# Other pieces with seven products instead of eight, and raw forms and weight kept in blocks of z, in an adjacency product with layer norm

**Profiler page.** How to read it: one execution, slowest core, us unless ns; L and a number is a source line. 1 busy time by engine, 2 the same in 40 slices (tenths; PEclk the granted TensorE clock), 3 DMA queues, 4 the chain that set the end, 5 groups by cost and what they waited for, 6 DMA issues and landing times.

```text
span 370.6 us, 4277 instructions
## 1 busy us (share of the span) xinstructions
PE 363.5 (98%) x1710; PEld 303.5 (82%) x1710; DVE 319.7 (86%) x360; ACT 203.5 (55%) x189; POOL 0.2 (0%) x4
## 2 busy tenths in 40 slices
PE   8999999999999999999999999999999999999993
PEld 4888888888898888888888888888889888888892
DVE  4788999989999998858999997985998998869586
ACT  5768637772736787454443597553263458654012
POOL 0000000000000000000000000000000000000000
PEclk9999999999999999999999999999999999999998
DMA  7998888578364685586634668569346458684002
GB/s 212 394 404 335 305 273 304 183 258 297 126 243 155 242 331 179 217 311 253 226 115 149 255 248 311 194 212 347 134 193 229 168 203 324 213 285 168 2 0 113
DMA packets 19667, 84.42 MB, mean 228 GB/s; under 512 B 2240, under 2 KB 3008, under 8 KB 11712
## 3 DMA queue, kind: packets, MB, share of 16 engines
q1 hardware_dynamic: 18496, 79.70, 59.7%
q10 hardware_dynamic: 1152, 4.46, 3.1%
HBM read 79.95 MB, written 4.19 MB: 227 GB/s over the span
## 4 chain that ended last, share of the span: by engine, by line
PE 98%; DVE 1%; issue 0%; DVEq 0%; ACT 0%; ACTq 0%
PE banks L745 86%; PE banks L815 5%; PE banks L779 5%; PE banks L740 1%; PE banks L875 1%; PE banks L856 0%; DVE rows_x L712 0%; DVE stats L582 0%; DVE rows_x L685 0%; DVE last_std L726 0%; DVEq L105 0%; ACT last_half_std L424 0%; DVE idle L617 0%; DVE last_moments L717 0%; DVE last_rstd L730 0%
## 5 line engine op out<-in xcount | busy, mean ns | idle before, releaser
L745 PE MATMUL banks<-adj_lo,x_hi 128*128 128x512 f32 (+1 forms) x400 | 153.1, 383 | 0.0
L745 PE MATMUL banks<-adj_hi,x_hi 128*128 128x512 f32 (+1 forms) x400 | 153.1, 383 | 0.0
L745 PE MATMUL banks<-adj_hi,x_lo 128*128 128x512 f32 (+1 forms) x400 | 153.1, 383 | 0.0
L484 DVE TENSOR_TENSOR adj_lo<-adj_raw,adj_hi 128x2048 fp32r<-128x2048 f32 x57 | 129.9, 2286 | 19.0 <-ACT adj_hi L312 15.1
L312 ACT ACTIVATE adj_hi<-adj_raw 128x2048 fp32r<-128x2048 f32 x39 | 74.4, 1914 | 39.7 <-PE banks L745 21.5
L745 PEld LDWEIGHTS banks<-adj_lo,x_hi 128*128 128x128 f32 x400 | 75.2, 188 | 14.7
L745 PEld LDWEIGHTS banks<-adj_hi,x_hi 128*128 128x128 f32 x400 | 75.2, 188 | 14.6
L745 PEld LDWEIGHTS banks<-adj_hi,x_lo 128*128 128x128 f32 x400 | 75.2, 188 | 14.6
L314 ACT ACTIVATE adj_hi<-adj_raw 128x1024 fp32r<-128x1024 f32 x20 | 21.2, 1060 | 35.9 <-PE banks L745 35.6
L320 ACT ACTIVATE adj_hi<-adj_sum 128x1536 fp32r<-128x1536 f32 x20 | 29.9, 1493 | 15.6 <-PE banks L745 15.6
L489 DVE TENSOR_TENSOR adj_lo<-adj_sum,adj_hi 128x1536 fp32r<-128x1536 f32 x20 | 35.0, 1752 | 1.2 <-ACT adj_hi L320 1.2
(11 more groups left out here) (88 smaller groups left out, 301.5 us busy)
## 6 DMA issues: line engine op xcount, KB each, us to landing
adj_raw<-adj_cols SPq DMA_DIRECT2D x59, 1024.0 KB, 4.9
rows_x<-x_rows SPq DMA_DIRECT2D x31, 256.0 KB, 5.9
z<-x_cols SPq DMA_DIRECT2D x16, 256.0 KB, 5.1
adj_raw<-adj_cols SPq DMA_DIRECT2D x12, 256.0 KB, 7.0
out<-rows_x ACTq DMA_DIRECT2D x3, 1024.0 KB, 4.2
adj_raw<-adj_cols SPq DMA_DIRECT2D x4, 512.0 KB, 8.7
out<-rows_x ACTq DMA_DIRECT2D x1, 768.0 KB, 3.3
rows_x<-x_rows ACTq DMA_DIRECT2D x2, 128.0 KB, 4.5
```

The source lines that it names most:

```text
L484: nc.vector.tensor_tensor(adj_lo[:, s, :, :], adj_raw[:, n % RAW, :, :], adj_hi[:, s, :, :].bitcast(F32), ALU.subtract).then_inc(lo_made, 1)
L745: mm = nc.tensor.matmul(ps, wp, ap[:, s, b, cols], start=(first and i == 0), stop=(last and i == 2))
```

**Starting point.**

| what | us |
|---|---|
| time, median of 3 (lowest to highest) | 372.25 (372.17 to 372.48) |
| profiled execution | 372.43 |
| its span | 370.6 |
| TensorE matmuls busy | 363.5 (98%), 1710 matmuls |
| VectorE busy | 319.7 (86%) |
| ScalarE busy | 203.5 (55%) |

**Reference program.**

```python
def reference(x, adj, L0_gnn_t, L0_gnn_weight):      # x (4096, 256), adj (4096, 4096), float32
    def _L0_gnn_ref(x, adj, t, weight):              # t (1,), weight (256, 256)
        ts = t[0]
        support = x @ weight
        return (1.0 - ts) * support + ts * (adj @ support)
    x = _layernorm(x + _L0_gnn_ref(x, adj, L0_gnn_t, L0_gnn_weight), axis=-1)
    return x
```

**Patch.** The pieces with seven products become (9, 11, 13), (5, 6, 8, 9, 11, 13), (3, 5, 6, 8, 9, 11, 13) and (3, 5, 6, 8, 9, 11) for the four pairs: 22 in place of 20, one more in pairs 2 and 3 each, and 5, 6 and 8, 9 stand side by side. The sums of a seven-product piece that follows another are formed after the low parts of the one before it, not ahead of them. `FORMED` grows from six to seven entries. To make room, the raw sums of x and the raw weight no longer have buffers of their own: the sums lie in block 3 of z and the weight in block 2 (split at piece 11 of pair 0), so the loads of transposed x into z in pair 0 begin at piece 12 instead of 10, blocks 2 and 3 wait for the splits, and the scaling of z in pair 0 comes at piece 15 instead of 14. The raw weight that the last two row tiles need is loaded a second time, into a raw adjacency buffer after piece 13 of the last pair.

```diff
--- before.py
+++ after.py
@@ -33,10 +33,10 @@
 
 SA, SB, SC = range(3)
 F4, F5, F6, F7 = range(4)
-SEVEN = ((9, 11, 13), (3, 5, 7, 9, 11, 13), (3, 5, 7, 9, 11, 13), (3, 5, 7, 9, 11))
-
-
-FORMED = (5, 7, 9, 11, 13, 3)
+SEVEN = ((9, 11, 13), (5, 6, 8, 9, 11, 13), (3, 5, 6, 8, 9, 11, 13), (3, 5, 6, 8, 9, 11))
+
+
+FORMED = (5, 6, 8, 9, 11, 13, 3)
 LATE = FORMED[-1]
 
 RAW = 3
@@ -51,8 +51,9 @@
 RSTD_AT = 6
 NORM_AT = 7
 HALF = ROW_TILES // 2
-XT_AT = (10, 6, 6, 6)
-W_LOAD_AT = 11
+XT_AT = (12, 6, 6, 6)
+W_LOAD_AT = 10
+W_AT = 11
 DRAIN = 2
 LAST = PIECES - 3
 ROWS_A, ROWS_B = slice(0, COLS // 2), slice(COLS // 2, COLS)
@@ -119,9 +120,11 @@
         adj_hi = sb("adj_hi", [P, SLOTS, BLOCKS, COLS], F32R)
         adj_lo = sb("adj_lo", [P, SLOTS, BLOCKS, COLS], F32R)
         z = sb("z", [P, BLOCKS, COLS])
-        f_raw = sb("f_raw", [P, 4, P])
+        f_raw = z[:, BLOCKS - 1, :].rearrange("p (b f) -> p b f", b=4)
         shared = adj_sum
-        w_raw = sb("w_raw", [P, HALVES * C])
+
+        w_first = z[:, BLOCKS - 2, :]
+        w_again = adj_raw[:, ((PAIRS - 1) * PIECES + LAST) % RAW, 0, :]
         w_hi = sb("w_hi", [P, HALVES * C], F32R)
         w_lo = sb("w_lo", [P, HALVES * C], F32R)
         idle = sb("idle", [P, COLS], mybir.dt.bfloat16)
@@ -236,6 +239,10 @@
             def load_rows(q, r):
                 sp.dma_start(rows_x[:, r:r + 2, :], x_v[:, q * ROW_TILES + r:q * ROW_TILES + r + 2, :]).then_inc(rows_landed, 16)
 
+            def load_weight(place):
+                sp.dma_start(place.rearrange("p (h f) -> p h f", h=HALVES),
+                             weight.rearrange("(h p) f -> p h f", p=P)).then_inc(w_landed, 16)
+
             def load(q, k):
                 n = q * PIECES + k
                 if q == 0 and 0 < k < HEAD:
@@ -263,8 +270,7 @@
                     if q == 0 and k == W_LOAD_AT:
                         sp.dma_start(t_col[:, :], t.rearrange("(a b) -> a b", a=1)
                                      .broadcast_to((P, 1))).then_inc(t_landed, 16)
-                        sp.dma_start(w_raw[:, :].rearrange("p (h f) -> p h f", h=HALVES),
-                                     weight.rearrange("(h p) f -> p h f", p=P)).then_inc(w_landed, 16)
+                        load_weight(w_first)
                     if q > 0 and k < 2:
                         if q == 1:
                             sp.wait_ge(x_lo_made, PIECES)
@@ -275,11 +281,17 @@
                     if XT_AT[q] <= k < XT_AT[q] + BLOCKS:
                         if q > 0:
                             sp.wait_ge(lo_made, LO[q - 1, "z"])
+                        if q == 0 and k == XT_AT[q] + BLOCKS - 2:
+                            sp.wait_ge(w_lo_made, 1)
+                        if q < 2 and k == XT_AT[q] + BLOCKS - 1:
+                            sp.wait_ge(f_lo_made, len(FORMED) - 1 + q)
                         sp.dma_start(z[:, k - XT_AT[q], :], xt[q, :, k - XT_AT[q], :]).then_inc(xt_landed, 16)
 
             sp.wait_ge(stored, (PAIRS - 1) * 16)
             for r in range(0, ROW_TILES, 2):
                 load_rows(PAIRS - 1, r)
+            sp.wait_ge(lo_made, LO[PAIRS - 1, LAST])
+            load_weight(w_again)
 
         @block.scalar
         def _(act):
@@ -330,7 +342,7 @@
             def f_high(k):
                 f = FORMED.index(k)
                 act.wait_ge(f_made, f + 1)
-                nc.scalar.activation(f_hi[:, f, :, :], f_raw[:, :, :], ACT.Copy).then_inc(f_hi_made, 1)
+                nc.scalar.activation(f_hi[:, f, :, :], f_raw, ACT.Copy).then_inc(f_hi_made, 1)
 
             def z_high(q):
                 s = SLOT[q, "z"]
@@ -385,13 +397,13 @@
                         f_high(LATE)
                     if k == SEVEN[q][-1] + DRAIN:
                         keep_p1(q)
-                    if k == XT_AT[q] + BLOCKS:
+                    if q == 0 and k == W_AT:
+                        act.wait_ge(w_landed, 16)
+                        nc.scalar.activation(w_hi[:, :], w_first, ACT.Copy).then_inc(w_hi_made, 1)
+                    if k == min(XT_AT[q] + BLOCKS, PIECES - 1):
                         scale_xt(q)
                     if q == 0:
                         continue
-                    if q == 1 and k == 0:
-                        act.wait_ge(w_landed, 16)
-                        nc.scalar.activation(w_hi[:, :], w_raw[:, :], ACT.Copy).then_inc(w_hi_made, 1)
                     if k == Z_AT:
                         z_high(q - 1)
                     if k == RSTD_AT:
@@ -493,6 +505,7 @@
                 f, stage = FORMED.index(k), (k % STAGE) * PIECE
                 if k == LATE:
                     dve.wait_ge(rows_landed, ROW_TILES // 2 * 16)
+                    dve.wait_ge(lo_made, LO[0, "z"])
                 else:
                     dve.wait_ge(x_landed[k % STAGE], (k // STAGE + 1) * 16)
                 b11, b12 = rows_x[:, stage, 0:P], rows_x[:, stage, P:C]
@@ -517,7 +530,7 @@
             def f_low(k):
                 f = FORMED.index(k)
                 dve.wait_ge(f_hi_made, f + 1)
-                nc.vector.tensor_tensor(f_lo[:, f, :, :], f_raw[:, :, :], f_hi[:, f, :, :].bitcast(F32),
+                nc.vector.tensor_tensor(f_lo[:, f, :, :], f_raw, f_hi[:, f, :, :].bitcast(F32),
                                         ALU.subtract).then_inc(f_lo_made, 1)
 
             def drain(q):
@@ -630,10 +643,12 @@
                         x_forms(k + 1)
                     if q == 1 and k + 1 == LATE:
                         x_forms(LATE)
-                    if k + 1 in SEVEN[q]:
+                    if k + 1 in SEVEN[q] and k not in SEVEN[q]:
                         form_sums(q, k + 1)
                     if q < PAIRS - 1 or k <= LAST:
                         low(q, k)
+                    if k + 1 in SEVEN[q] and k in SEVEN[q]:
+                        form_sums(q, k + 1)
                     if q == PAIRS - 1 and k == LAST:
                         low_part(LAST + 1, R1_BLOCKS)
                     if q == PAIRS - 1 and k == LAST + 1:
@@ -650,15 +665,14 @@
                     if k == SEVEN[q][-1] + DRAIN:
                         drain(q)
                     if q == 0:
-                        if k == XT_AT[q] + BLOCKS - 1:
+                        if k == W_AT:
+                            dve.wait_ge(w_hi_made, 1)
+                            nc.vector.tensor_tensor(w_lo[:, :], w_first, w_hi[:, :].bitcast(F32),
+                                                    ALU.subtract).then_inc(w_lo_made, 1)
                             dve.wait_ge(t_landed, 16)
                             nc.vector.tensor_scalar(one_minus_t[:, :], t_col[:, :], -1.0, 1.0, ALU.mult,
                                                     ALU.add).then_inc(t_made, 1)
                         continue
-                    if q == 1 and k == 0:
-                        dve.wait_ge(w_hi_made, 1)
-                        nc.vector.tensor_tensor(w_lo[:, :], w_raw[:, :], w_hi[:, :].bitcast(F32),
-                                                ALU.subtract).then_inc(w_lo_made, 1)
                     if k == Z_AT:
                         make_z(q - 1)
                         z_low(q - 1)
@@ -791,7 +805,7 @@
                 three(joint(q)[:, 0, :], x_hi[:, k1, h1], x_lo[:, k1, h1], s, A11, ALL_ROWS, first, last)
                 three(direct(q)[:, 0, :], x_hi[:, k2, h1], x_lo[:, k2, h1], s, A12, ALL_ROWS, False, False)
                 three(direct(q)[:, 1, :], x_hi[:, k2, h2], x_lo[:, k2, h2], s, A21, ALL_ROWS, False, False)
-                if q == 0 or (q == 1 and k == LATE):
+                if q == 0 or k == LATE:
                     pe.wait_ge(f_lo_made, f + 1)
                 mm = three(direct(q)[:, 2, :], f_hi[:, f, F4, :], f_lo[:, f, F4, :], s, A22, ALL_ROWS, False, False)
                 mm.then_inc(used, 1)
@@ -853,7 +867,7 @@
                 pe.wait_ge(last_z_made, z_parts)
                 rows = slice(r % 4 * P, (r % 4 + 1) * P)
                 for h in halves:
-                    mm = nc.tensor.matmul(last_place(r), z[:, r // 4 * 2 + h, rows], w_raw[:, h * C:(h + 1) * C],
+                    mm = nc.tensor.matmul(last_place(r), z[:, r // 4 * 2 + h, rows], w_again[:, h * C:(h + 1) * C],
                                           start=(h == 0), stop=(h == HALVES - 1))
                 return mm
 
@@ -881,6 +895,7 @@
                     mm = plain(q, k, (A21, A22), ROWS_B, joint(q), (h,))
                 mm.then_inc(last_y_made, 1)
             pe.wait_ge(part_made, 1)
+            pe.wait_ge(w_landed, 32)
             project_last(6, (0,), 3)
             project_last(7, (0,), 3)
             project_last(6, (1,), 4).then_inc(projected, 1)
```

**Effect.** New time over old: 1.0149, so slower.

The time rises from 372.28 us (372.17 to 372.48) to 377.77 us (377.56 to 378.42), a ratio of 1.0149 (95% interval 1.0137 to 1.0161): slower, by about 5.5 us.

The account below looks back on a forecast made before the run. The prediction took TensorE to bound the kernel: 372.25 us, less 1.36 us for six matmuls, plus 2.2 us of waiting in pairs 2 and 3, gave 373.1 us. It predicted 373.0 us, range 370.8 to 375.5.

Parts of the forecast that it names:

- TensorE sets the end of the kernel before, and six matmuls are worth 1.36 us: On TensorE, whose matmuls follow without a gap: six fewer at 0.227 us each take 1.36 us off the path.
- weight, forms and late scaling fit into slack: Late scaling of z in pair 0, the weight and the forms: fit into existing slack, no time added.
- The step on pair 1: Pair 1: keeps six seven-product pieces and skips piece 3, which gives it the lead it needs; no loss counted.
- The step on pairs 2 and 3: VectorE in pairs 2 and 3: piece 7 just in time, piece 10 1.1 us late per pair; 2.2 us come back.

**Why the prediction was wrong.**

**Main cause of the measured outcome.** In pairs 1 to 3, four seven-product pieces (5, 6, 8, 9) stand ahead of piece 10, and VectorE and ScalarE cannot prepare them as fast as TensorE works them off, while the four slots of `adj_hi` and `adj_lo` keep the two from working far ahead. The kernel went from 372.3 to 377.8 us: TensorE's waits and the restarts behind them cost 2.3, 2.5 and 2.5 us in pairs 1, 2 and 3, all of it at piece 10 in pair 1 and most of it there in pairs 2 and 3 (the rest at piece 7), and the six matmuls that went gave back only 1.36 us. With piece 8 made plain in these three pairs the kernel took 372.94 us and TensorE waited nowhere. That took away 4.3 us of VectorE's work per pair together with the handoff at piece 9, in which VectorE waits 1.1 us for ScalarE's high parts after its sums; the handoff is part of the cause, as filling it gave back 1.3 us in pairs 2 and 3 (below). With the seven-product pieces back at every other place (3, 5, 7, 9, 11, 13) and the new storage kept it took 372.54 us, level with the kernel before (372.46 us in the same comparison).

**What the two engines are held between, in pair 1.** The first point is set by the four slots. Two neighbours fill them, so the sums of piece 6 can be split only once TensorE is through with piece 4, at 124.3 us in pair 1. This caps VectorE's lead, whatever it saved before. The second point is the start of piece 10. From the first TensorE needs four times 4.76 us and once 5.44 us, 24.5 us, to reach piece 10 at 148.8 us. The other two engines need 1.5 us for ScalarE to split the sums of 6, and then, from 126.07 us on, VectorE's row: low sums of 6 (1.7), scale and shift (0.9), sums of 8 (2.6), low parts of 7 (2.2), all of 8 (4.1), sums of 9 (2.7), handoff (1.1), all of 9 (4.0), a wait for piece 11 to land (0.5), sums of 11 (2.6), low parts of 10 (2.2). That is 24.6 us, and it ended at 150.7 us, 1.9 us late. The profile page's 88% of VectorE hides this: in pair 1 it was busy 80.95 of 91.04 us, with its spare time before and behind this stretch.

The evidence for the cap is what came of savings ahead of it. With 2.0 us per pair of row statistics left out at piece 4, only 1.0 us in all came back (376.78 us), and in pair 1 VectorE stood 1.77 us for the split sums of piece 6. In pair 2, where piece 3 is a seven-product piece too, the same four slots held it one piece earlier: VectorE stood 1.53 us for the high parts of piece 5, which ScalarE could start only when TensorE was through with piece 2.

**The step "TensorE sets the end of the kernel before, and six matmuls are worth 1.36 us" was right.** At 0.227 us each they went. The step "weight, forms and late scaling fit into slack" held as far as it was tried: with the pieces back at their old places and the new storage the kernel took 372.54 us against 372.46 us. That run has six sets of forms, so the seventh was not tried by itself.

**The step on pair 1 failed.** It said that a pair with six seven-product pieces that skips piece 3 has the lead it needs, so it put 0 us there; 2.3 us were lost. Leaving out the work of a seven-product piece at 3, 4.3 us, brought VectorE to the low sums of piece 5 at 118.20 us instead of 118.56 us. Of the rest, 2.2 us went into waits for the row sums, which follow TensorE's projection until 108.0 us, 1.3 us into a later end of z, as VectorE first stood 3.04 us for the later scaling of z, and 0.4 us into small gaps. How much of the 2.3 us the later scaling cost with the new places was not tried. But a larger lead could hardly have been used: the 2.0 us of statistics left out gave back 0.6 us in this pair. With the row sums moved one piece later VectorE waited 2.02 us for piece 5 to land, and the time stayed at 377.64 us; behind that stands the cap of the slots. Work left out upstream is not a lead when the engine then waits for data or for a free slot.

**The step on pairs 2 and 3 had the right mechanism and place, and a term too small.** It forecast piece 7 just in time and piece 10 1.1 us late per pair, with 2.0 us in the sum for two handoffs and nothing for gaps or restarts. Measured in pair 2 were 0.4 us at piece 7 and 1.8 us more at piece 10, 2.2 us late in all; 0.3 us more went because TensorE's first matmuls behind the last wait follow each other more slowly (186 matmuls in 42.46 us instead of 42.17 us). That makes 2.5 us per pair. From the end of piece 5 to the low parts of piece 10 it summed 29.3 us, and VectorE took 30.3 us (211.0 to 241.3 us in pair 2). The missing 1.0 us is in seams, the places where one instruction waits for the one before. Each handoff of neighbours took 1.1 to 1.2 us instead of 1.0. A sum that waits for the low part just ahead of it on the same engine starts about 0.1 us after it, where an instruction without a wait starts 0.08 us before the end of the one ahead. Where two engines have nothing to spare, that counts in full.

**What the range did with it.** The sum stood at 373.1 us, with 2.2 us of waiting in place of the 7.3 us of waits and restarts. 2.3 us of the difference are pair 1 and 2.8 us the mis-sized terms of pairs 2 and 3. The top of the range, 375.5 us, allowed for pair 1 alone (375.4 us), but neither for the mis-sized terms alone (375.9 us) nor for both.

**How the loss could shrink.** With the low parts of the second neighbour made in two halves the kernel took 375.40 us (374.34 to 377.70), 1.3 us less in pairs 2 and 3 and nothing in pair 1, where piece 11 landed at 145.8 us in either case. That load starts only when VectorE has made the low parts of piece 8 and so freed a raw buffer, so the three raw buffers too tie the two engines together here; more buffers or slots were not tried. The Trainium skill, page "Perfetto Trace Analysis", section "Optimizing Scalar/DVE Operations", says that if "Scalar/Vector aren't saturated, but are causing bubbles on other engines, breaking up instructions may allow work to be completed sooner"; the trace agrees in pairs 2 and 3 (1.3 us each) and shows no gain in pair 1, where a transfer was next. With the low parts of piece 7 cut to a quarter (1.6 us of VectorE work less per pair; these parts of the result are left out) the kernel took 376.06 us: VectorE then waited up to 1.13 us for ScalarE, which had four rows to normalize first. How the 2.3 to 2.5 us divide among the slots, ScalarE's order and VectorE's amount of work was not separated further; that the fourth seven-product piece ahead of piece 10, with the handoff that it brings, is too much is shown.

**What to carry to other kernels.**

To see whether helper engines keep up, do not add work from the start of a stage or read the busy share. Find the last point at which free buffers or slots hold them back, and add each engine's work and the handoffs from there to the first deadline. A unit of work that takes twice the slots leaves half as many units of lead in the same ring of slots, so it seems best to give it neighbours of the kind that takes one slot, as the kernel before does (nothing in between was tried but piece 8 made plain). And a piece that saves 0.7 us of the bounding engine for 4.3 us of another is worth it only where the other has that slack between those two points.

**What the runs showed of the hardware that was not expected.**

- An own result waited for costs VectorE about 0.1 us more than an independent instruction. The second sum starts 0.03 us behind the end of the first (120.05 + 1.23 = 121.28, next start 121.31 us), and two independent low parts overlap by about 0.08 us (4.49 us for two of 2.285 us).
- VectorE's float32 `tensor_tensor` took 0.69 us for 512 columns and 2.29 us for 2048 in all these traces. The Trainium skill, page "VectorE: DVE Perf Modes", section "The TRN2 errata — SBUF-src ops pay a fixed extra latency per instruction", gives (N + 151) / 0.96 ns, by which these are 0.69 and 2.29 us; the trace agrees.
- A 1 MB load that took 4.9 us in the median stands in the chain with 8.35 us in pair 1 (137.43 to 145.78 us), where a 1 MB store had been issued at 136.40 us. The load at the same place in pair 2 took 7.5 us (from 228.5 us), behind a store issued at 227.17 us. That the store delayed them was not tried.
